# Cross-attention block: layer norms and bias additions moved to other steps of the iteration, normalised rows in buffers of their own

### Which function is being tuned?

```python
h1 = _ln(x, ln1_g, ln1_b)
x = _attn(h1, h1, a1_wq, a1_wk, a1_wv, a1_wo, a1_bo, ...) + x       # 8-bit fake-quantised q, k, v, probabilities
h2 = _ln(x, ln2_g, ln2_b)
x = _attn(h2, context, a2_wq, a2_wk, a2_wv, a2_wo, a2_bo, ...) + x
h3 = _ln(x, ln3_g, ln3_b)
a, g = jnp.split(h3 @ ff_w1 + ff_b1, 2, axis=-1)
x = a * jax.nn.gelu(g, approximate=False) @ ff_w2 + ff_b2 + x
```

### What was edited?

The second and third norm write to new buffers `h2` and `h3`, from which TensorE now transposes, so ACT no longer waits for the residual copies; instead DVE waits for them before the first attention output of the next group overwrites the rows. The first norm of the next group moves: statistics from step 1 to 3, `ln_rstd` from 1 to 4, `ln_norm` from 2 to 5. The copy `xb2` moves from step 2 to 3, `xb3` from 3 to 8, `xr` from step 0 of its iteration to step 14 of the one before.

```diff
+        h2 = sb("h2", [P, GS, D], F32)
+        h3 = sb("h3", [P, GS, D], F32)
...
-                    transposes(it, kind, arg, xa)
+                    transposes(it, kind, arg, h2)
...
-                    transposes(it, kind, arg, x2)
+                    transposes(it, kind, arg, h3)
...
 ACT:
-            def ln_norm(st, x, g):
+            def ln_norm(st, dst, x, g):
...
-                    last = act.activation(x[:, s, :], x[:, s, :], ACT.Identity, scale=rstd[:, st, s:s + 1],
+                    last = act.activation(dst[:, s, :], x[:, s, :], ACT.Identity, scale=rstd[:, st, s:s + 1],
...
                 if t == 3 and it.has(-1):
-                    act.wait_ge(xb2_done, i)
-                    ln_norm(1, xa, i - 1)
-                if t == 2 and it.has(1):
-                    ln_norm(0, xin, i + 1)
+                    ln_norm(1, h2, xa, i - 1)
                 if t == 4 and it.has(-2):
-                    act.wait_ge(xb3_done, i - 1)
-                    ln_norm(2, x2, i - 2)
+                    ln_norm(2, h3, x2, i - 2)
+                if t == 5 and it.has(1):
+                    ln_norm(0, xin, xin, i + 1)
...
 DVE:
+                    if arg == 0 and it.has(-1):
+                        dve.wait_ge(xb2_done, i)
                     dve.tensor_tensor(xa[:, arg, :], L[bank][:, 0:D], xr[:, arg, :], ALU.add)...
...
+                    if arg == 0 and it.has(-2):
+                        dve.wait_ge(xb3_done, i - 1)
                     dve.tensor_tensor(x2[:, arg, :], L[bank][:, 0:D], xb2[:, arg, :], ALU.add)...
...
-                if t == 1 and it.has(1):
+                if t == 3 and it.has(1):
                     dve.wait_ge(x_in, (i + 2) * 16)
                     ln_stats(it, 0, xin, i + 1)
...
 POOL:
-                    if t == 0 and it.has(0):
-                        pool.wait_ge(xr_in, (i + 1) * 16)
-                        with_bias(xr, xr, 0).then_inc(xb1_done, 1)
                     if b1.has_duo(t1):
                         normalise(b1, t1)
                     if t == 1 and it.has(-1):
                         ln_rstd(it, 1, i - 1)
-                    if t == 1 and it.has(1):
-                        ln_rstd(it, 0, i + 1)
-                    if t == 2 and it.has(-1):
+                    if t == 3 and it.has(-2):
+                        ln_rstd(it, 2, i - 2)
+                    if t == 3 and it.has(-1):
...
                         with_bias(xb2, xa, 1).then_inc(xb2_done, 1)
-                    if t == 3 and it.has(-2):
-                        ln_rstd(it, 2, i - 2)
+                    if t == 4 and it.has(1):
+                        ln_rstd(it, 0, i + 1)
+                    if t == 8 and it.has(-2):
                         wait_x2(pool, it)
                         pool.wait_ge(out_done, (i - 2) * 32 + 16)
                         with_bias(xb3, x2, 2).then_inc(xb3_done, 1)
+                    if t == 14 and it.has(1):
+                        pool.wait_ge(xr_in, (i + 2) * 16)
+                        with_bias(xr, xr, 0).then_inc(xb1_done, 1)
```

More of the change, by code:

```diff
@@ L965, in body @@
                         ln_rstd(it, 1, i - 1)
-                    if t == 1 and it.has(1):
-                        ln_rstd(it, 0, i + 1)
-                    if t == 2 and it.has(-1):
+                    if t == 3 and it.has(-2):
+                        ln_rstd(it, 2, i - 2)
+                    if t == 3 and it.has(-1):
+                        wait_all_before(pool, it)
                         if it.has(-2):
                             wait_x2(pool, it)
-                        else:
-                            wait_all_before(pool, it)
                         with_bias(xb2, xa, 1).then_inc(xb2_done, 1)
-                    if t == 3 and it.has(-2):
-                        ln_rstd(it, 2, i - 2)
+                    if t == 4 and it.has(1):
+                        ln_rstd(it, 0, i + 1)
+                    if t == 8 and it.has(-2):
                         wait_x2(pool, it)
```

### What did one profiled run look like?

How to read it: one execution, slowest core, us unless ns; L and a number is a source line. 1 busy time by engine, 2 the same in 40 slices (tenths; PEclk the granted TensorE clock), 3 DMA queues, 4 the chain that set the end, 5 groups by cost and what they waited for, 6 DMA issues and landing times.

```text
span 3242.3 us, 65395 instructions
## 1 busy us (share of the span) xinstructions
PE 2717.2 (84%) x16476; PEld 1991.7 (61%) x16476; DVE 2171.3 (67%) x4384; ACT 2354.3 (73%) x7930; POOL 2247.2 (69%) x4582
## 2 busy tenths in 40 slices
PE   2568888898888898888889888889888888988887
PEld 2346666666666666666666666666666666666666
DVE  3477667766766666766676766776776767677652
ACT  0478777777877777877777777777887777788762
POOL 0487777777777767777776777776777777677742
PEclk9778999999999899989899989999999999999999
DMA  2233233333323333323333223233332333323211
GB/s 83 52 72 59 63 71 64 69 69 62 72 62 69 65 67 68 66 62 69 66 69 66 62 62 71 63 69 69 62 72 62 69 66 70 68 62 67 64 36 30
DMA packets 617875, 209.88 MB, mean 65 GB/s; under 512 B 548305, under 2 KB 617297, under 8 KB 617297
## 3 DMA queue, kind: packets, MB, share of 16 engines
q1 hardware_dynamic: 617552, 207.06, 30.1%
HBM read 55.99 MB, written 16.78 MB: 22 GB/s over the span
## 4 chain that ended last, share of the span: by engine, by line
PE 49%; POOL 20%; ACT 13%; issue 10%; DVE 5%; DMA 1%; POOLq 1%; SPq 0%; DVEq 0%; ACTq 0%
PE L L433 28%; PE L L454 15%; POOL pn L933 14%; ACT ex L578 8%; POOL rstd L947 3%; PE S L514 3%; ACT L578 2%; PE O L530 2%; PE L L425 1%; POOL xb L952 1%; DVE hq_lo L789 1%; ACT gelu L606 1%; DVE y L825 1%; DVE hf_lo L789 1%; POOL neg_mean L944 1%
## 5 line engine op out<-in xcount | busy, mean ns | idle before, releaser
L933 POOL TENSOR_SCALAR pn<-ex,inv_total,inv_delta 128x128 uint8<-128x128 f32 x4096 | 1859.1, 475 | 802.0 <-DVE inv_total L764 801.9
L578 ACT ACTIVATE ex<-S,shift 128x128 f32<-128x128 f32 x4096 | 1286.4, 391 | 392.8 <-POOL pn L933 382.8
L732 DVE TENSOR_REDUCE negmax<-S 128x8 f32<-128x1024 f32 x512 | 622.6, 1216 | 101.9 <-PE S L514 96.7
L578 ACT ACTIVATION_READ_ACCUMULATOR ex<-S,shift 128x1 f32 x2176 | 498.3, 229 | 0.0
L454 PE MATMUL L<-w,y 128*128 128x256 f32 x2048 | 466.1, 381 | 30.9 <-DVE hq_lo L789 30.0
L454 PE MATMUL L<-wo,o 128*128 128x256 f32 x1024 | 317.3, 437 | 156.2 <-ACT o L585 129.4
L433 PE MATMUL L<-hf_hi,w_hi 128*128 128x512 f32 x1024 | 442.2, 432 | 2.2 <-DVE hf_lo L789 1.6
L454 PEld LDWEIGHTS L<-w,y 128*128 128x128 f32 x2048 | 381.5, 190 | 88.6 <-DVE hq_lo L789 37.1
L433 PE MATMUL L<-hf_lo,w_hi 128*128 128x512 f32 x1024 | 407.0, 397 | 0.0
L433 PE MATMUL L<-hf_hi,w_lo 128*128 128x512 f32 x1024 | 406.1, 397 | 0.0
L756 DVE TENSOR_REDUCE total<-ex 128x4 f32<-128x512 f32 (+1 forms) x352 | 306.5, 871 | 40.3 <-ACT ex L578 40.2
(11 more groups left out here) (100 smaller groups left out, 4354.9 us busy)
## 6 DMA issues: line engine op xcount, KB each, us to landing
xin<-in_x SPq DMA_DIRECT2D x32, 512.0 KB, 3.9
xr<-in_x SPq DMA_DIRECT2D x32, 512.0 KB, 3.6
xin<-in_ctx SPq DMA_DIRECT2D x32, 512.0 KB, 3.5
out<-xb SPq DMA_DIRECT2D x64, 256.0 KB, 2.2
pt<-pn SPq DMA_TRANSPOSE x512, 3.1
ex<-in_ff_w SPq DMA_DIRECT2D x2, 1024.0 KB
w<-in_ff_w SPq DMA_DIRECT2D x1, 1024.0 KB, 7.6
ex<-in_a_wq SPq DMA_DIRECT2D x2, 256.0 KB
```

The costliest lines, as they stand in the source:

```text
L578: last = act.activation(ex[:, r, h * P:(h + 1) * P], S[:, 2 * r + q, (h % 4) * P:(h % 4 + 1) * P], ACT.Exp, bias=shift[:, r, h:h + 1], sca ...
L732: dve.tensor_reduce(negmax[:, r, :], heads(S[:, 2 * r:2 * r + 2, :].rearrange("p a n -> p (a n)")), AX.X, ALU.max, negate=True).then_inc(m ...
L933: last = pool.tensor_scalar(low[:, h, :, 0], ex[:, r, h * P:(h + 1) * P], inv_total[:, r, h:h + 1], inv_delta[:, 4 * att + 3:4 * att + 4], ...
```

### How long did it take before?

| | |
|---|---|
| median of 3 runs | 3247.81 us (3238.88 to 3249.07) |
| profiled execution, its time and its span | 3244.13 us, span 3242.3 us |
| busy PE, weight loads, DVE, ACT, POOL | 84%, 61%, 67%, 73%, 69% |
| mean granted TensorE clock | 0.923 |
| chain that ended last | PE 49%, POOL 20%, ACT 13%, issue 10%, DVE 5% |
| POOL `pn` | 4096 calls, 475 ns each, 1859.1 us |
| POOL residual copies with bias | 96 calls, 2.34 to 2.35 us each |
| POOL `rstd` | 96 calls, 1044 ns each |

### Did it help?

Change in run time: +3.7%.

The changed kernel takes 3372.61 us (median of 4 runs, 3367.30 to 3378.22) against 3248.44 us for the kernel before in the same rounds: ratio 1.0371, 95% interval 1.0341 to 1.0401. The forecast was 3265 us, slower by 17 us; the measured loss is 124 us, outside its range.

A forecast was written before the change was run, and what follows sets the result against it. TensorE was taken as nearly gapless except in steps 3 and 4, where it waits behind POOL's line. 2.1 us added less 1.3 taken gave 0.8 us in 31 iterations, 25 us, taken as 17: 3265 us, range 3205 to 3305.

The forecast's parts named there:

- the right side: Whole kernel: slower, chance 0.50, against 0.33 for faster and 0.17 for within 0.3%.
- where the scaling costs: ACT, step 5: scaling after q's evictions, before step 6's exponentials, adds 2.1 us an iteration; earlier spare time can't be used.
- the term for the clock: TensorE, whole kernel: a shorter pause may cost less of the clock, so 17 us of loss taken instead of 25.
- the 1.3 us taken: POOL, steps 2 and 3: without `xb2` ahead, step 2's `pn` and TensorE's restart come 1.3 us earlier an iteration.
- the other moves: POOL: the moves of `xr` and `xb3` land in idle time, or nearly; no cost was counted.
- The stated other side: Scaling fits ACT's waits, 1.3 us stay, some clock regained: 1.5 us an iteration, 3200 us; chance of faster 0.33.

### Why the forecast had the right side and missed the size: the clock

**The main cause.** The change moves ACT's scaling of the next group's first norm, four instructions of together 2.07 us, from step 2, where it was hidden under a busy TensorE, to the end of step 5, behind the evictions of the q projection. There it delays the exponentials of step 6 and the GELUs, which TensorE waits for, and behind that second pause of the iteration TensorE's matmuls ran slow in 26 of 29 iterations, at a mean granted clock of 0.57 in the one looked at closely. With the scaling moved to just ahead of those evictions (the reordered kernel), and every other part of the change left in, the kernel took 3240.95 us against 3241.84 us of the kernel before: the loss of 3.7% was gone. With the scaling alone moved late in the kernel before, it took 3324.91 us, 2.5% more.

**Right: where the scaling costs.** The forecast said that ACT's spare time in step 5 lies ahead of q's evictions and can't be used behind them. The exponentials of step 6 started 2.12 us later than before, measured from the end of step 3's v projection, and the reordered kernel showed that those 2 us were free one place earlier. The size was right too: 2.1 us in each of 31 iterations are 65 us, and TensorE idled 60.7 us less in the reordered kernel than in the changed one (507.2 against 567.9); with the scaling alone late in the kernel before, it idled 50.5 us more than before.

**Wrong: the term for the clock.** The forecast added 2.1 us of delay, took off 1.3 us for a shorter line on POOL, and so came to 0.8 us an iteration or 25 us; it took 17, "since a shorter pause may cost less of the clock". The clock entered as a gain of 8 us; it was the largest loss. TensorE needed 80.4 us more for the same matmuls (2797.6 against 2717.2 us), two thirds of the 123.2 us by which the profiled span grew; time without work made the other 42.8 us. About two thirds of the 80.4 us hang on the place of the scaling: in the reordered kernel the matmuls took 2744.3 us, 53.3 less. The stretch behind the pause (the output projection, the two up projections and what stands between them and the transposes of step 7) took 5.67 us in the changed kernel, on average of 29 iterations, and 3.76 us both before and in the reordered kernel. The other 27.1 us came without any late scaling: the q projection of step 5 took 4.53 us on average in the reordered kernel and 4.74 in the changed one, 3.52 before.

That this is the clock, and not ACT's pace, was shown by adding work: six extra matmuls an iteration in the pause kept the clock at 1.00 there and made the changed kernel faster, from 3.7% over the kernel before to 1.3%; its own matmuls then took 2705.9 us. The 1.3% that stay go with the delay itself: time in which TensorE idled or ran the extra matmuls was 573.3 us, against 525.1 us of idling in the kernel before. The trace of the kernel before held the warning: in its pause of steps 3 and 4 the clock stood at 0.50, and TensorE already waited 0.87 us for the GELU in step 7, so 2 us more there made a second pause. The forecast priced the delay and not what follows a longer pause.

**Wrong in size: the 1.3 us taken.** The forecast let the `pn` of step 2 start 1.3 us earlier, without `xb2` ahead of it, and TensorE restart 1.3 us earlier too. The `pn` started 0.85 us earlier, TensorE restarted 0.74 us earlier (15.69 against 16.43 us, from the end of step 3's v projection), and in the same iteration the q projection then took 5.42 us instead of 4.53, more of it at the low clock, so that it ended 0.15 us later than before. On average it took 1.22 us longer, more than the restart gained. Over the whole kernel, the change without the first norm's move took 3235.80 us: it saved 34 us of TensorE's idle time, not far from the 40 us that 1.3 us in 31 iterations make, and lost 31 us to longer matmuls, so it was 0.2% faster.

**Nearly right: the other moves.** `xr` cost nothing that shows. `xb3` ahead of the `pn` of step 8 made the exponentials of step 10 wait 0.94 us in the traced iteration; this is in the reordered kernel too, which is as fast as the kernel before.

**The stated other side** was that the scaling fits into ACT's waits and some clock comes back. Where the change puts it, it does not; it does fit one place earlier; even then the clock did not come back (2744.3 us of matmuls), and the kernel was only as fast as before.

What is open: with the scaling alone late in the kernel before, the loss was 2.5%, in the changed kernel 3.7%. The trace shows where the difference lies: the stretch of step 7 was slow in 17 of 29 iterations there, in 26 in the changed kernel, and the q projection of step 5 was no slower than before there (3.53 us), and 4.74 us in the changed kernel. Why the clock behind a pause of the same length is low in one iteration and full in another, and which of the other moves slows the q projection, was not separated. The extra matmuls of step 6 brought the q projection down to 3.77 us with all those moves in place, so it isn't a fixed price of any of them.

### What carries over to other kernels?

Work that is moved "to a quieter step" has to be placed by what stands behind it on its own engine: here the same 2 us cost nothing ahead of an instruction that waits for TensorE, and 3.7% of the kernel behind it. When a change makes a pause of TensorE longer or adds a second one, price the matmuls behind it at the low clock as well, from rows of the same kernel; here the place of the scaling cost 60.7 us of waiting and 53.3 us of longer matmuls. A quick test for it is a few overwritten matmuls in the pause: if the kernel gets faster with more work and the granted clock behind the pause is full, it was the clock.

### What did the runs show of the hardware?

A 128x512 matmul of these projections shows 0.39 us at a granted clock of 1.00 and 0.63 us at 0.50, the two levels of 2.4 and 1.2 GHz. In the kernel before, a wait of 0.87 us in an otherwise busy stretch left the clock at 1.00; in the changed kernel, two waits of 1.23 and 1.46 us with two short groups of matmuls between them were followed by a stretch at 0.57. The length of the waits alone does not settle it: in the kernel before with only the scaling late, the second wait was 1.46 or 1.54 us in each of 29 iterations, and the stretch behind it took 3.75 to 3.77 us, the time at full clock, in 12 of them and 5.29 to 6.64 us in 17.

The Trainium skill says of this gate, in "TensorE: Matmul & The Clock Gate", Part 1: "the default state is throttled, and activity releases the throttle." The trace agrees: the extra matmuls, whose results are overwritten, kept the clock at 1.00. The same page, in "HAM oscillation — how this bites in real kernels", describes a matmul loop that waits in each turn and then starts each turn slow, so that the price is paid in every turn; here the new pause was paid for in 26 of 29 iterations. Part 1 also says, of the slow matmuls at the start of a kernel, that for modelling their price is under 1% of a typical kernel's span. That figure does not carry over to a loop that slows down again and again: the 80.4 us here are 2.5% of 3242.3 us.
